# A graph layer's round loop: the gathered tiles of a unit summed in the unit itself, and the first unit's gathers issued in the preparation

## The diff under test

The first unit's source and target lists are loaded in the preparation, and 12 of its 16 gathers are issued there, two before each fetch group from the third on and four behind the last; before the first of them GpSimd waits until the rows of h are in DRAM. The other four gathers stand at the head of the units' block. TensorE sums the tiles of unit s in unit s, VectorE makes the one-hots accordingly (those of pieces 0 and 1 a unit ahead), and the sums behind the last unit are gone. The gathered tiles lie at another place of SBUF, behind what the preparation uses.

```diff
@@ -55,6 +55,7 @@
 FETCH = 2
 FETCHES = -(-ROWS_ALL // P)
 READY = 10
+AHEAD = 6
 PARTS_OF = 3 * DENSE
 SPLITS = 2
 ROW = SPLITS * D
@@ -225,7 +226,6 @@
         dense_all = fetch(UNITS * PARTS_OF).rearrange("p (u c) -> p u c", c=PARTS_OF)
         byte_one = fetch(1).bitcast(I32)
 
-        near_rows = near(GATHERED * ROW, near_r).rearrange("p (t d) -> p t d", d=ROW)
         near_onehot = near(2 * PIECE * NEAR_COLS, near_r).rearrange("p (s t w) -> p s t w", s=2, w=NEAR_COLS)
         counts = [near(HALF * P, near_r).rearrange("p (b w) -> p b w", w=P) for _ in range(2)]
         low_match = near(2 * DENSE * P // KEY_BYTES).bitcast(FP8).rearrange("p (v t n) -> p v t n", v=2, t=DENSE)
@@ -234,6 +234,8 @@
         match = match_flat.bitcast(FP8).rearrange("p (v t n) -> p v t n", v=2, t=DENSE)
         node_sums = near(D)
         dense_now = near(2 * PARTS_OF).rearrange("p (v k t) -> p v k t", v=2, k=3)
+        assert near_at[0] >= fetch_at[0]
+        near_rows = near(GATHERED * ROW, near_r).rearrange("p (t d) -> p t d", d=ROW)
         idx = near(2 * GATHERED).rearrange("p (v t) -> p v t", v=2).bitcast(I32)
         targets = near(2 * GATHERED).rearrange("p (v t) -> p v t", v=2).bitcast(I32)
         rel_now = near(2 * GATHERED).rearrange("p (v t) -> p v t", v=2)
@@ -887,6 +889,22 @@
         def source_bank(g):
             return 1 + 2 * (g % 2)
 
+        def near_sources(sp, s, v):
+
+            at = sp.value_load(edge_from[0:1, bass.ds(s, 1)], min_val=0, max_val=E)
+            sp.dma_start(idx[:, v, :], a["sources"][bass.ds(at, NEAR_EDGES)].rearrange("(p t) -> p t", t=GATHERED)
+                         ).then_inc(idx_in[v], 16)
+            wait(sp, rel_made, s - 1)
+            sp.dma_start(targets[:, v, :], a["targets"][bass.ds(at, NEAR_EDGES)].rearrange("(p t) -> p t", t=GATHERED)
+                         ).then_inc(targets_in[v], 16)
+
+        def gather_piece(pool, v, q):
+
+            for t in range(q * PIECE, (q + 1) * PIECE):
+                pool.indirect_dma_start(near_rows[:, t, :].bitcast(F32), None, h_dram,
+                                        bass.IndirectOffsetOnAxis(ap=idx[:, v, t:t + 1], axis=0)
+                                        ).then_inc(gathered[q], 16)
+
         nc.all_engine_barrier()
         unit_rounds_all = nc.values_load(unit_rounds_i[0:1, 0:1], min_val=1, max_val=TILES)
         with nc.Fori(0, unit_rounds_all):
@@ -908,6 +926,7 @@
 
                     first_nodes_in(0)
                     send_rows(sp, next_made, next_out)
+                    near_sources(sp, 0, 0)
                     for g in range(FETCH_GROUPS):
                         if g == FETCH_GROUPS - 1:
                             for k in range(2):
@@ -926,6 +945,12 @@
                 @block.gpsimd
                 def _(pool):
                     for g in range(FETCH_GROUPS):
+                        if g == 2:
+                            for s in range(4):
+                                pool.wait_ge(h_out[s], 16 * (CHUNKS // 4 + (2 if s == 0 else 0)))
+                            pool.wait_ge(idx_in[0], 16)
+                        if g >= 2:
+                            gather_piece(pool, 0, g - 2)
                         wait(pool, edges_turned, g - 1)
                         pool.sem_inc(fetching, 1)
                         for j in pieces_of(g):
@@ -934,6 +959,8 @@
                                 fetched[0:n, g % 2, j % FETCH, :].bitcast(I32), None, a["edge_rows"],
                                 bass.IndirectOffsetOnAxis(ap=row_idx[0:n, j:j + 1], axis=0)
                             ).then_inc(edges_fetched[g % 2], 16)
+                    for q in range(FETCH_GROUPS - 2, AHEAD):
+                        gather_piece(pool, 0, q)
 
                 @block.scalar
                 def _(act):
@@ -1018,14 +1045,10 @@
                         wait(sp, matched, (s - 1) * SETS)
                         sp.dma_start(dense_now[:, v].rearrange("p k t -> p (k t)"),
                                      dense_dram[:, bass.ds(s * PARTS_OF, PARTS_OF)]).then_inc(dense_in[v], 16)
-                        for q in range(PIECES):
-                            wait(sp, gathered[q], (s - 1) * (16 * PIECE))
-                        at = sp.value_load(edge_from[0:1, bass.ds(s, 1)], min_val=0, max_val=E)
-                        sp.dma_start(idx[:, v, :], a["sources"][bass.ds(at, NEAR_EDGES)].rearrange("(p t) -> p t", t=GATHERED)
-                                     ).then_inc(idx_in[v], 16)
-                        wait(sp, rel_made, s - 1)
-                        sp.dma_start(targets[:, v, :], a["targets"][bass.ds(at, NEAR_EDGES)].rearrange(
-                            "(p t) -> p t", t=GATHERED)).then_inc(targets_in[v], 16)
+                        if not (isinstance(s, int) and s == 0):
+                            for q in range(PIECES):
+                                wait(sp, gathered[q], (s - 1) * (16 * PIECE))
+                            near_sources(sp, s, v)
 
                     load(0, 0)
                     load(0, 1)
@@ -1046,15 +1069,10 @@
                         for q in range(PIECES):
                             wait(pool, near_done, (n - 1) * PIECES + (q + 1))
                             pool.sem_inc(gathering, 1)
-                            for t in range(q * PIECE, (q + 1) * PIECE):
-                                pool.indirect_dma_start(
-                                    near_rows[:, t, :].bitcast(F32), None, h_dram,
-                                    bass.IndirectOffsetOnAxis(ap=idx[:, v, t:t + 1], axis=0)
-                                ).then_inc(gathered[q], 16)
-
-                    for s in range(4):
-                        pool.wait_ge(h_out[s], 16 * (CHUNKS // 4 + (2 if s == 0 else 0)))
-                    unit(0, 0)
+                            gather_piece(pool, v, q)
+
+                    for q in range(AHEAD, PIECES):
+                        gather_piece(pool, 0, q)
                     unit(0, 1)
                     with pool.Fori(1, PAIRS) as i:
                         unit(i, 0)
@@ -1087,18 +1105,18 @@
                                 pe.sem_inc(opened, 1)
                             list_set(v, c, k)
 
-                    def pack(s, v, c, half, opening=False):
+                    def pack(s, v, c, half):
                         pe.wait_ge(list_kept, s * KEPT + (2 * c + half + 1) * SETS)
                         first, last = LISTS[c]
                         for j in range(first + half * HALF, min(last, first + (half + 1) * HALF)):
                             mm = pe.matmul(dense_sums[v], counts[half][:, j - first - half * HALF, :],
-                                           h_split[:, j * ROW:(j + 1) * ROW], start=(opening and j == 0),
+                                           h_split[:, j * ROW:(j + 1) * ROW], start=False,
                                            stop=(j == BLOCKS - 1), skip_group_check=True)
                         mm.then_inc(packed, 1)
 
                     def sums(n, v, q):
                         if q == 0:
-                            wait(pe, dense_added, n)
+                            wait(pe, dense_added, n - 1)
                             wait(pe, near_added, n - 1)
                         pe.wait_ge(near_made, n * PIECES + (q + 1))
                         pe.wait_ge(gathered[q], (n + 1) * (16 * PIECE))
@@ -1115,11 +1133,11 @@
 
                     def fold(s, v):
                         pe.wait_ge(splits_summed, s + 1)
-                        wait(pe, near_added, s)
+                        pe.wait_ge(near_added, s + 1)
                         pe.matmul(dense_sums[v][:, 0:DENSE_NODES], node_sums, ident[:, 0:DENSE_NODES],
                                   start=True, stop=True, skip_group_check=True).then_inc(folded, 1)
 
-                    def unit(turn, v, opening=False, second=False):
+                    def unit(turn, v, opening=False):
                         s = turn * 2 + v
                         for c in range(len(LISTS)):
                             lists(s, v, c, opening)
@@ -1128,29 +1146,24 @@
                             elif not opening:
                                 pack(s - 1, 1 - v, len(LISTS) - 1, 1)
                             pieces = range(PIECES_AT[c], PIECES_AT[c + 1])
-                            if not opening:
-                                sums(s - 1, v, pieces[0])
-                            pack(s, v, c, 0, opening)
-                            if not opening:
-                                for q in pieces[1:]:
-                                    sums(s - 1, v, q)
-                                if c == 1 and not second:
-                                    fold_near(s - 2, 1 - v)
-                                if c == 2:
-                                    fold(s - 1, 1 - v)
+                            sums(s, v, pieces[0])
+                            pack(s, v, c, 0)
+                            for q in pieces[1:]:
```

(59 more changed lines are left out.)

## The program it belongs to

```python
def _L0_gnn_ref(h, edge_index, edge_attr, ...):
    src, dst = (edge_index[0], edge_index[1])
    e = relu(_bn(edge_attr @ ee_w1 + ee_b1, ee_g1, ee_bb1)) @ ee_w2 + ee_b2
    h = h + segment_sum(e, dst, num_segments=N)
    neigh = segment_sum(h[src], dst, num_segments=N)      # the round loop computes this
    z = h + neigh
    z = relu(_bn(z @ mlp_w1 + mlp_b1, mlp_g1, mlp_bb1))
    z = relu(_bn(z @ mlp_w2 + mlp_b2, mlp_g2, mlp_bb2))
    return z

x = _layernorm(x + _L0_gnn_ref(x, ...), axis=-1)
```

## Where the time went without the edit

| | us |
|---|---|
| median of 3 runs (1943.52 to 1948.05) | 1945.39 |
| the profiled execution's own time | 1942.29 |
| its span | 1940.2 |
| PE busy, share of the span | 1771.0 (91%) |
| POOL busy | 1340.8 (69%) |
| DVE busy | 1498.9 (77%) |
| ACT busy | 1024.9 (53%) |
| gathers, L1050, x848: busy, mean of one | 803.9, 948 ns |
| packing matmuls, L1094, x5194: busy, mean of one | 725.3, 286 ns |
| sums of gathered tiles, L1106, x848: busy, mean of one | 171.6, 284 ns |

### One profiled run, no edit

The page is one execution under the profiler, slowest core; times in us unless marked ns, Lnnn a source line. Parts: engine busy times, 40 slices in busy tenths (PEclk is TensorE's granted clock), DMA queues, the critical chain, the costliest instruction groups (busy, mean ns, idle before and its releaser), DMA issues. The chain is left out here.

```text
span 1940.2 us, 58189 instructions
## 1 busy us (share of the span) xinstructions
PE 1771.0 (91%) x18779; PEld 1686.2 (87%) x18779; DVE 1498.9 (77%) x3298; ACT 1024.9 (53%) x3063; POOL 1340.8 (69%) x1324
## 2 busy tenths in 40 slices
PE   6699999999998425999999999999999999999765
PEld 6699999999997214999999999999999999999424
DVE  4399999999998557777877777787778777776366
ACT  0122222222222234777777777777777777777376
POOL 4288888888885023777777777777777777777305
PEclk9799999999999766999999999999999999999788
DMA  9533333333333763333333333333333333333217
GB/s 240 135 99 107 107 98 108 102 103 108 100 105 90 200 209 82 102 108 108 107 107 109 106 107 108 108 107 107 109 106 107 109 107 107 107 109 110 58 29 236
DMA packets 141838, 221.81 MB, mean 114 GB/s; under 512 B 49161, under 2 KB 90888, under 8 KB 141748
## 3 DMA queue, kind: packets, MB, share of 16 engines
q0 software_dynamic: 41664, 112.84, 20.2%
q1 hardware_dynamic: 97451, 107.86, 19.9%
q10 hardware_dynamic: 2689, 0.70, 0.3%
HBM read 200.00 MB, written 21.30 MB: 114 GB/s over the span
## 5 line engine op out<-in xcount | busy, mean ns | idle before, releaser
L1050 POOL DMA_INDIRECT near_rounded<-h_scratch,near x848 | 803.9, 948 | 285.5 <-issue 228.8
L1164 ACT CAST near_rounded<-ps 128x250 fp32r<-128x250 f32 (+1 forms) x2650 | 765.0, 388 | 300.3 <-PE ps L1094 146.6
L1094 PE MATMUL ps<-h_split,near_rounded 128*128 128x256 f32 x5194 | 725.3, 286 | 0.5 <-ACT near_rounded L1164 0.5
L1094 PEld LDWEIGHTS ps<-h_split,near_rounded 128*128 128x128 f32 x5194 | 652.9, 189 | 0.9 <-ACT near_rounded L1164 0.9
L1192 DVE TENSOR_SCALAR near<-ps,near 128x123 int32<-128x123 f32 x1325 | 438.1, 398 | 30.5 <-PE ps L1070 18.3
L597 PE MATMUL ps<-edge 128*128 128x96 f32 x3328 | 415.1, 278 | 0.0
L597 PEld LDWEIGHTS ps<-edge 128*128 128x128 f32 x3328 | 389.7, 193 | 0.0
L1070 PE MATMUL ps<-near 128*128 128x100 fp8e4 (+1 forms) x6625 | 334.8, 207 | 15.8 <-DVE near L1194 15.8
L539 ACT ACTIVATE early<-early 128x512 fp32r<-128x512 f32 x208 | 145.4, 720 | 385.4 <-DMA early<-in_edges_t 361.2
L1070 PEld LDWEIGHTS ps<-near 128*128 128x128 fp8e4 x6625 | 305.4, 98 | 25.5 <-issue 16.7
L553 POOL TENSOR_TENSOR early_rounded<-early 128x512 fp32r<-128x512 f32 x208 | 265.6, 1277 | 45.8 <-ACT early L539 45.7
(11 more groups left out here) (174 smaller groups left out, 954.5 us busy)
## 6 DMA issues: line engine op xcount, KB each, us to landing
early<-in_edges_t SPq DMA_DIRECT2D x416, 128.0 KB, 2.5
near_rounded<-h_scratch,near POOLq DMA_INDIRECT x848
edge<-in_edges SPq DMA_DIRECT2D x26, 512.0 KB, 5.2
h_scratch<-h_split SPq DMA_DIRECT2D x24, 512.0 KB, 3.4
edge<-in_x_t SPq DMA_DIRECT2D x24, 256.0 KB, 3.8
late<-in_x_t SPq DMA_DIRECT2D x24, 256.0 KB, 3.7
out<-late SPq DMA_DIRECT2D x24, 256.0 KB, 3.0
near<-dense_scratch SPq DMA_DIRECT2D x53, 37.5 KB
```

The source lines that it names most:

```text
L1050: pool.indirect_dma_start(near_rows[:, t, :].bitcast(F32), None, h_dram, bass.IndirectOffsetOnAxis(ap=idx[:, v, t:t + 1], axis=0)).then_in ...
L1094: mm = pe.matmul(dense_sums[v], counts[half][:, j - first - half * HALF, :], h_split[:, j * ROW:(j + 1) * ROW], start=(opening and j == 0) ...
L1164: act.copy(counts[half][:, 0:blocks, k * SET * SLOTS:(k + 1) * SET * SLOTS].rearrange("p b (t w) -> p b t w", w=SLOTS), ps[:, LIST_BANKS[k ...
```

## A guess before measuring

The prediction took TensorE and GpSimd together to set the pace; gathers ending 17.4 us earlier, less 4.0 lost behind them, gave 13.4 net, perhaps 0.6 more from the dense layers: 1931.5 us, 1927 to 1938 eight times in ten.

## On the chip

The kernel now needs 0.58% less time.

The changed kernel takes 1933.95 us (median of 4 runs, 1931.48 to 1937.32), the kernel before 1946.72 us with its further run (median of 4, 1943.52 to 1949.10). The ratio is 0.9942, 95% interval 0.9930 to 0.9953: 9 to 14 us faster.

What follows compares the result with a forecast made beforehand.

Steps and rivals of the forecast that it cites:

- an earlier end of the gathers: End of GpSimd's gather chain: near 1802.5 instead of 1819.9, 17.4 us earlier.
- The loop is unchanged, only its ends count: Units' loop: sums and the gathers refilling their tiles both move one unit earlier, their distance stays; only the ends change.
- Two engines set the pace, GpSimd with 20.0 us a unit: The round: TensorE busy 979 of 980 us, GpSimd gathering every 1.252 us without pause, 20.0 us per unit's 16.
- The second unit's gathers start about 16.9 us behind the start of the units' block, and lose 1.7 us more to the slow first matmuls: Front of the units: gathers start near 759.2 instead of 777.88, then lose about 1.7 us to half-clocked matmuls.
- VectorE's extra work ahead of the fifth match set: Opening unit: relative targets and two one-hots delay TensorE's entry, about 756.7, by about 1.3 us.
- 832 gathers take 1041.6 us and end near 1802.5: GpSimd's chain after the front: same duration as before, ending near 1802.5, not at 1819.9.
- 4.0 us are lost behind the last gather (8.8 against 4.8): Back: last sums, 18 packing matmuls, two reductions, folds and adds take about 8.8 us against 4.8.
- Nothing is lost in the preparation: Preparation: two gathers (2.5 us) precede each later fetch, but VectorE and ScalarE set the 4.9 us cadence; no loss.
- The strongest way to a slower kernel: Preparation: fetches queue behind gathers, four groups stretch from 4.9 to 9 us, 16.4 lost, 1948 us; chance of slower 0.03.
- 0.6 us more from the dense layers, with no half-clocked tail ahead of them: Dense layers after the units: perhaps 0.6 us gained beyond the net 13.4.

## Review

### Why the prediction was right, and where it was off

The forecast was 1931.5 us, 14 us faster, with 1927 to 1938 as range; measured were 1933.95 us and a ratio of 0.9942, about 11 to 13 us faster. The main cause of the measured outcome: GpSimd needs 20.05 us for a unit's 16 gathers and TensorE 19.76 us for a unit's matrix work, so at the end of the kernel before GpSimd was most of a unit behind (its last gather began 12.8 us after the last packing matmul had ended, and 1.5 us before it when GpSimd had two gathers less per unit), and the sums of the last unit stood alone behind all units and waited for gathers issued at 1.25 us each. From the last packing to the last add took 18.61 us before and takes 2.65 us now. Two runs separate the parts of the change. With the sums moved and no early gathers the ratio was the same, 0.9941 (0.9920 to 0.9962), and with the early gathers alone it was 1.0001 (0.9991 to 1.0010). So the gain is the place of the sums; what the early gathers add to it is at most some 2 us, an estimate from the traces that the times neither show nor exclude. Two further runs show GpSimd's part: with two of 16 gathers left out the old order's tail shrank from 18.61 to 6.61 us, and the whole change was then worth 0.5 us instead of 12.5.

From the start of the preparation to the first dense layer, in the terms of the forecast: 17.4 us were to be gained by an earlier end of the gathers, 4.0 lost behind it and nothing lost in the preparation, 13.4 in all. Measured were 18.2, 4.6 and 1.1, which is 12.5. That the total came so near is in part luck, as 0.8 us more gain made up for half of the 1.7 us by which the losses were larger than forecast.

Point by point:

- *The loop is unchanged, only its ends count.* Right: from the second unit's start on TensorE to the end of the last packing 1031.61 us before, 1031.67 after.
- *Two engines set the pace, GpSimd with 20.0 us a unit.* Too coarse. TensorE alone sets it, at 19.76 us, for the first 41 intervals, and GpSimd only the last ten (the last six after). GpSimd was busy without a pause all along, which shows that it works without rest, not that others wait for it. The sum survived, because GpSimd's chain is the one that ends last, in both kernels.
- *The second unit's gathers start about 16.9 us behind the start of the units' block, and lose 1.7 us more to the slow first matmuls.* Right: 16.3 us and 1.6 us, 1.3 of it in a stretch with a granted clock of 0.76. VectorE's extra work ahead of the fifth match set cost 1.0 us, not 1.3.
- *832 gathers take 1041.6 us and end near 1802.5.* They took 1042.1 us in the kernel before and 1043.2 now, with the 1.6 us of pauses in it, and ended at 1804.5; 1.6 us of the difference to 1802.5 was there ahead of the preparation, before anything changed.
- *4.0 us are lost behind the last gather (8.8 against 4.8).* 9.4 against 4.8, so 4.6: small, but on the low side.
- *Nothing is lost in the preparation.* The mis-sized term. It took 36.55 us against 35.43. Of this 0.6 us is the first fetch landing later; in the six traces the wait from the start of the preparation to the first use of a fetch is 4.9 to 6.3 us with and without early gathers (4.91 us with the early gathers alone), so it cannot be put down to them. From the first use of a fetch to the units' block the kernels with early gathers took 30.4 to 30.7 us, those without 30.1, so 0.3 to 0.6 us is theirs. The strongest way to a slower kernel, fetches stretched from 4.9 to 9 us, did not happen. The groups came every 5.0 us: a fetch issued by 719.28 was first used at 724.29, directly behind ScalarE's work on the group before and without a wait for the fetch. So the work on VectorE and ScalarE set the cadence, as the forecast said.
- *0.6 us more from the dense layers, with no half-clocked tail ahead of them.* Not borne out. The first layer was 2.1 us shorter, and the second layer and the norm with the store were 2.4 us longer (below).

The early gathers, which the prediction costed with the rest as one change, were never given a gain of their own in it. Its account of the front holds only with them: the start of the second unit's gathers hung on the first unit's sums, 16.3 us behind the start of the units' block. Without them it hung on GpSimd's own first 16 gathers and came at 20.8 us, and the kernel was as fast, because the preparation was 1.0 us shorter, no pauses followed and GpSimd's gathers went 0.03 us a unit faster in that execution. In the old order their gain is nothing, as the sums that free the tiles come one unit later.

### What to carry to other kernels

When an engine that feeds the loop's pacing engine runs only a little slower than it, look behind the last pass: its backlog comes out there in one piece, and work that consumes its output is better placed inside the passes than behind them. Here that took the end from 18.61 to 2.65 us. An idle gap on the slow engine is worth filling only if what follows the gap can then start sooner; here, in the old order, 12 us of it grew to 30 us with no effect, because the next gathers waited for tiles to be freed. To see which of two nearly equal engines paces a loop, compare the interval between passes over its whole length: busy shares of 99.9% and an issue chain without a gap stood side by side here, and only the step from 19.76 to 20.05 us told them apart.

### What the runs showed that I had not expected

What the first dense layer gained was lost again in the stages behind it. Windows of the first dense layer, the second, and norm with store (last columns: granted clock, DMA share, GB/s), kernel before:

```profile
1825.38:1853.92 28.54, 23.33 (x50) 10.22 (x51) 18.32 (x30) 18.07 (x28) 0.00 (x0) 0.92 0.00 0
1853.92:1888.87 34.95, 25.18 (x51) 9.18 (x51) 24.77 (x42) 27.29 (x42) 1.33 (x2) 0.89 0.10 31
1888.87:1940.20 51.33, 30.71 (x200) 26.49 (x200) 33.56 (x63) 31.15 (x59) 29.77 (x24) 0.87 0.69 230
```

and after:

```profile
1814.53:1840.96 26.43, 21.22 (x50) 9.44 (x51) 18.41 (x30) 18.07 (x28) 0.00 (x0) 0.98 0.00 0
1840.96:1877.48 36.52, 26.41 (x50) 9.70 (x51) 24.82 (x42) 27.37 (x42) 1.33 (x2) 0.83 0.09 29
1877.48:1929.60 52.12, 32.46 (x200) 28.52 (x200) 33.46 (x63) 31.04 (x59) 29.91 (x24) 0.83 0.68 226
```

The pause of TensorE between the layers is 5.2 us in both, yet the clock that follows it is lower after. It is not a rule of the change: with the sums moved and no early gathers the first layer took 26.44 us (clock 0.99) and the second 35.04 us (0.89), and the two kernels with 14 gathers a unit, whose tail ran at 1.00 as it did in the changed kernel, took 28.1 us (0.93) and 36.1 to 36.4 us (0.83). Over the six traces these last stages take 112.9 to 116.4 us. What decides it stays open.

GpSimd's 16 gathers took 20.05 us per unit before, 20.03 after, 20.02 with the early gathers alone and 20.00 with the sums moved alone, each steady through its own execution. The spread is about 2.4 us over 52 units, as large as the differences of 1 to 2 us read above; the runs do not show whether it belongs to the kernel or to the execution.

A gather of 128 rows held GpSimd 0.95 us, a fetch of 45 rows from another table still 0.91 to 0.94 us. So fewer rows per gather would hardly have relieved it, though no run tried that; fewer gathers did.
